# Spreading VectorE's side work and three transfers over the slots of an attention loop in a post-norm decoder layer

### Which function is being tuned?

```python
def attn(x, Wq, Wk, Wv, bq, bk, bv, Wo, bo):
    q = einsum('bse,hed->bhsd', x, Wq) + bq[None, :, None, :]      # k and v likewise
    scores = einsum('bhsd,bhtd->bhst', q, k) / sqrt(64)
    attn = softmax(where(causal, scores, -inf), axis=-1)
    out = einsum('bhst,bhtd->bhsd', attn, v)
    return out.transpose(0, 2, 1, 3).reshape(B, S, 16 * 64) @ Wo + bo

def ffn(x, kernel, input_scale, kernel_scale, bias):               # x in bfloat16
    x_q = (x / input_scale).astype(float8_e4m3fn)
    k_q = (kernel / kernel_scale).astype(float8_e4m3fn)
    return (x_q @ k_q * (input_scale * kernel_scale)).astype(bfloat16) + bias

x = layernorm(x + attn(x, ...))
x = layernorm(x + xattn(x, ctx, ctx, ...))
x = layernorm(x + ffn(x, ...))
```

### What was edited?

- The ten operations that prepare the feed-forward weights (`ffn_weights`), before one block late in slot LAST - 4 = 27, are done in nine pieces, one a slot in slots 21 to 29, between the second group of maxima and `low_half(u + 2, 0)`.
- VectorE's low half of the next sequence's x, before one operation of 512 columns after slot 2 of a sequence, is done in four of 128 columns in its slots 2 to 5, at that same place; ScalarE's high half comes one slot earlier for all but the first such split.
- At the start, the second part of x's first low half goes from GpSimd to VectorE.
- The transfer of x in natural layout (1 MB) becomes eight, one a slot; that of the output weights (512 KB) becomes four.

```diff
--- before.py
+++ after.py
@@ -39,7 +39,7 @@
     f32, f32r, bf16, i32 = mybir.dt.float32, mybir.dt.float32r, mybir.dt.bfloat16, mybir.dt.int32
     ALU, ACT, AX = mybir.AluOpType, mybir.ActivationFunctionType, mybir.AxisListType
     LAST = UNITS - 1
-    LOADS = 16 * len(consts)
+    LOADS = 16 * len(later)
     ctx = ExitStack()
     with ctx:
         sb = lambda name, shape, dt=f32: ctx.enter_context(nc.sbuf_tensor(name, shape, dt))
@@ -235,7 +235,7 @@
                     elif b == 0:
                         pe.wait_ge(w_lo_out, p + 1)
                     elif p == 0:
-                        pe.wait_ge(x_lo_out, b + 2)
+                        pe.wait_ge(x_lo_out, 2 + NT * b)
                     if v:
                         pe.wait_ge(ql_out, v)
                         pe.wait_ge(kl_out, v)
@@ -394,7 +394,7 @@
             act.wait_ge(const_in, CONSTS)
             for u in range(-2, LAST):
                 slot(u)
-                if u % PAIRS == 2 and u // PAIRS + 1 < B:
+                if u % PAIRS == 1 and u > 0 and u // PAIRS + 1 < B:
                     split_x(u // PAIRS + 1)
             steps["scalar"] = exponentials, reciprocal, carry
 
@@ -402,10 +402,12 @@
         def _(dve):
             V = nc.vector
 
-            def split_x(b):
+            def split_x(b, i):
+
                 dve.wait_ge(x_hi_out, b + 2)
-                xs = slice(b * S, (b + 1) * S)
-                V.tensor_tensor(x_lo[:, xs], x_t[:, b, :], x_hi[:, xs].bitcast(f32), ALU.subtract).then_inc(x_lo_out, 1)
+                xs = slice(b * S + i * T, b * S + (i + 1) * T)
+                V.tensor_tensor(x_lo[:, xs], x_t[:, b, i * T:(i + 1) * T], x_hi[:, xs].bitcast(f32), ALU.subtract
+                                ).then_inc(x_lo_out, 1)
 
             def maxima(v, k):
                 dve.wait_ge(max_done, 3 * v + k + 1)
@@ -433,6 +435,10 @@
                 if has(u + 1):
                     maxima(u + 1, 0)
                     maxima(u + 1, 1)
+                if 0 <= u % PAIRS - 2 < 4 and u // PAIRS + 1 < B:
+                    split_x(u // PAIRS + 1, u % PAIRS - 2)
+                if 0 <= u - UNITS + 11 < 9:
+                    ffn_weights(u - UNITS + 11)
                 if has(u + 2):
                     low_half(u + 2, 0)
                 if u == LAST - 1:
@@ -441,8 +447,6 @@
                     maxima(u + 1, 2)
                 if has(u + 2):
                     low_half(u + 2, 1)
-                if u == LAST - 4:
-                    ffn_weights()
                 if has(u - 1):
                     inverse(u - 1)
                 if u == LAST - 1:
@@ -473,20 +477,27 @@
                         scalar=mask_s[:, k:k + 1], in1=kept["kx_hi"][:, :, k, :].bitcast(f32), op0=ALU.mult, op1=ALU.subtract)
                 last.then_inc(keys_out, 1)
 
-            def ffn_weights():
-
-                dve.wait_ge(later_in, LOADS)
-                V.reciprocal(kept["sc_r"][:, :], sc_s[:, :]).then_inc(prep, 1)
-                V.tensor_tensor(kept["sc_p"][:, :], sc_s[:, 0:1], sc_s[:, 1:2], ALU.mult).then_inc(prep, 1)
-                V.tensor_copy(kept["neg_sel"][:, :, :], sel_s[:, :].unsqueeze(2).broadcast_to([128, 4, C])).then_inc(prep, 1)
-                dve.wait_ge(prep, 3)
-                V.tensor_scalar(kept["sc_20"][:, :], kept["sc_r"][:, 0:1], 2.0 ** 20, None, ALU.mult).then_inc(prep, 1)
-                V.tensor_scalar(fk_v[:, :], fk_s[:, :], kept["sc_r"][:, 1:2], None, ALU.mult).then_inc(prep, 1)
-                dve.wait_ge(prep, 5)
-                for n, step in enumerate(rounding(V, fk_v[:, :], fk_m[:, :], i32, ALU)):
-                    step().then_inc(prep, 1)
-                    dve.wait_ge(prep, 6 + n)
-                V.tensor_tensor(kept["fkq"][:, :], fk_v[:, :], fk_m[:, :], ALU.add).then_inc(prep, 1)
+            def ffn_weights(n):
+
+                v, m = fk_v[:, :], fk_m[:, :]
+                steps_of = rounding(V, v, m, i32, ALU)
+                if n == 0:
+                    dve.wait_ge(later_in, LOADS)
+                    V.reciprocal(kept["sc_r"][:, :], sc_s[:, :]).then_inc(prep, 1)
+                    V.tensor_tensor(kept["sc_p"][:, :], sc_s[:, 0:1], sc_s[:, 1:2], ALU.mult).then_inc(prep, 1)
+                elif n == 1:
+                    V.tensor_copy(kept["neg_sel"][:, :, :], sel_s[:, :].unsqueeze(2).broadcast_to([128, 4, C])
+                                  ).then_inc(prep, 1)
+                elif n == 2:
+                    dve.wait_ge(prep, 3)
+                    V.tensor_scalar(kept["sc_20"][:, :], kept["sc_r"][:, 0:1], 2.0 ** 20, None, ALU.mult).then_inc(prep, 1)
+                    V.tensor_scalar(v, fk_s[:, :], kept["sc_r"][:, 1:2], None, ALU.mult).then_inc(prep, 1)
+                elif n < 8:
+                    dve.wait_ge(prep, n + 2)
+                    steps_of[n - 3]().then_inc(prep, 1)
+                else:
+                    dve.wait_ge(prep, 10)
+                    V.tensor_tensor(kept["fkq"][:, :], v, m, ALU.add).then_inc(prep, 1)
 
             def first_weights():
                 dve.wait_ge(w_in, 16)
@@ -500,7 +511,13 @@
                 dve.wait_ge(k_done, 1)
                 V.tensor_scalar(k_hi[:, 0, :], aux[1], bias_qk[:, 1, 0:1], None, ALU.add).then_inc(kh_out, 1)
 
+            def first_low_half():
+                dve.wait_ge(x_hi_out, 2)
+                V.tensor_tensor(x_lo[:, FIRST[1]], x_t[:, 0, FIRST[1]], x_hi[:, FIRST[1]].bitcast(f32),
+                                ALU.subtract).then_inc(x_lo_out, 1)
+
             first_weights()
+            first_low_half()
             dve.wait_ge(const_in, CONSTS)
             dve.wait_ge(filled, 1)
             first_keys()
@@ -513,8 +530,6 @@
             low_half(1, 1)
             for u in range(LAST):
                 slot(u)
-                if u % PAIRS == 2 and u // PAIRS + 1 < B:
-                    split_x(u // PAIRS + 1)
             steps["vector"] = (inverse,)
 
         @block.gpsimd
@@ -583,7 +598,7 @@
             def add_bias(b):
 
                 if b == 0:
-                    pool.wait_ge(x_nat_in, 16)
+                    pool.wait_ge(x_nat_in, 16 * 2 * B)
                     pool.wait_ge(bias_out, 1)
                 x = kept["x_s"][:, b, :, :]
                 nc.gpsimd.tensor_tensor(x, x, kept["bias_bc"][:, :].unsqueeze(1).broadcast_to([128, NT, E]), ALU.add
@@ -599,7 +614,6 @@
             nc.gpsimd.memset(ones64[:, :], 1.0)
             nc.gpsimd.memset(shift[:, :, :].bitcast(f32), 0.0).then_inc(filled, 1)
             split_first(0)
-            split_first(1)
             for u in range(-2, LAST):
                 slot(u)
             steps["gpsimd"] = sum_keys, add_bias, product
@@ -639,8 +653,10 @@
                     cross(v - 2)
                 for dst, src in later[v - 1:v] if v else ():
                     sp.dma_start(dst, src).then_inc(later_in, 16)
-                if v == len(later) + 1:
-                    sp.dma_start(kept["x_s"][:, :, :, :], x_nat).then_inc(x_nat_in, 16)
+                if 0 <= v - len(later) - 1 < 2 * B:
+                    b, half = divmod(v - len(later) - 1, 2)
+                    tiles = slice(2 * half, 2 * half + 2)
+                    sp.dma_start(kept["x_s"][:, b, tiles, :], x_nat[:, b, tiles, :]).then_inc(x_nat_in, 16)
             cross(LAST - 1)
             cross(LAST)
 
@@ -1191,7 +1207,10 @@
                                 ("ffn_b", [128, F], bf16)):
             t = ctx.enter_context(nc.sbuf_tensor(name + "_s", shape, dt))
             consts.append(t)
-            later.append((t[tuple(slice(None) for _ in shape)], a[name]))
+            if name == "wo":
+                later += [(t[:, p:p + 2, :], a[name][:, p:p + 2, :]) for p in range(0, PAIRS, 2)]
+            else:
+                later.append((t[tuple(slice(None) for _ in shape)], a[name]))
         consts_in = ctx.enter_context(nc.semaphore("consts_in"))
         f32r = mybir.dt.float32r
         kept = {name: ctx.enter_context(nc.sbuf_tensor(name, shape, dt)) for name, shape, dt in (
```

### Where does the old version spend its time?

One profiled execution on the slowest core, in us unless ns is written; L12 is line 12 of the kernel. 1 busy time (PEld: TensorE's weight loads), 2 busy tenths in 40 slices (PEclk: granted clock), 3 DMA queues, 4 the chain that ended last, 5 costly groups with the idle time before them and its releaser, 6 DMA issues.

```text
span 403.5 us, 11412 instructions
## 1 busy us (share of the span) xinstructions
PE 371.3 (92%) x4374; PEld 271.0 (67%) x4374; DVE 283.2 (70%) x926; ACT 240.9 (60%) x384; POOL 278.4 (69%) x370
## 2 busy tenths in 40 slices
PE   7889999999999999999999996999989999997821
PEld 5767777777766777667776884777777765553310
DVE  3777777777777677787777678665337537689796
ACT  2467677666766667766676664556131446779941
POOL 4499978987877778887788876678755504033775
PEclk9999999999999999999999999899999999999985
DMA  7121131111114111111111110111000000000001
GB/s 254 34 55 22 24 63 17 15 28 28 15 19 119 15 29 18 17 15 19 25 15 15 15 30 1 22 23 13 15 2 15 0 2 2 2 0 2 28 26 52
DMA packets 46853, 11.24 MB, mean 28 GB/s; under 512 B 39376, under 2 KB 45648, under 8 KB 46672
## 3 DMA queue, kind: packets, MB, share of 16 engines
q1 hardware_dynamic: 46656, 10.39, 13.8%
q10 hardware_dynamic: 144, 0.13, 0.1%
HBM read 5.12 MB, written 1.05 MB: 15 GB/s over the span
## 4 chain that ended last, share of the span: by engine, by line
PE 74%; DVE 11%; ACT 5%; issue 5%; DMA 2%; SPq 2%; POOL 0%; POOLq 0%; DVEq 0%; ACTq 0%
PE banks L200 15%; PE banks L167 14%; PE banks L249 9%; PE banks L814 8%; PE banks L221 5%; PE banks L173 5%; PE banks L149 4%; PE banks L858 3%; PE banks L871 2%; DVE unused L419 2%; PE banks L837 2%; DMA shift<-neg_max 2%; PE banks L185 2%; PE banks L794 1%; SPq L625 1%
## 5 line engine op out<-in xcount | busy, mean ns | idle before, releaser
L419 DVE CUSTOM_DVE_ANT_0 unused<-banks,neg_mask 128x512 bf16<-128x512 f32 (+3 forms) x256 | 112.6, 486 | 44.2 <-PE banks L149 43.8
L340 ACT ACTIVATE probs<-banks 128x768 f32<-128x768 f32 (+1 forms) x96 | 84.9, 884 | 65.6 <-PE banks L173 65.4
L200 PE MATMUL banks<-probs,v_nat 128*32 128x512 f32 (+3 forms) x1024 | 74.7, 433 | 0.0
L534 POOL TENSOR_SCALAR_AFFINE_SELECT probs<-probs 128x256 f32<-128x256 f32 x128 | 51.0, 411 | 21.9 <-ACT probs L340 21.4
L555 POOL TENSOR_TENSOR attn_t<-attn_t,r_neg 128x512 f32<-128x512 f32 x32 | 41.2, 1289 | 34.4 <-DMA r_neg<-r_neg 34.4
L200 PEld LDWEIGHTS banks<-probs,v_nat 128*32 128x32 f32 x1024 | 34.3, 110 | 38.1 <-issue 32.1
L1013 POOL TENSOR_TENSOR rstd<-var_e,halves 128x4 f32<-128x4 f32 (+1 forms) x16 | 14.3, 897 | 56.9 <-DVE var_e L1090 56.6
L167 PE MATMUL banks<-q_hi,k_hi 64*128 64x256 f32 (+3 forms) x256 | 44.0, 335 | 1.6 <-ACT probs L340 1.6
L173 PE MATMUL banks<-shift,ones_r 64*128 64x256 f32 (+3 forms) x256 | 42.4, 322 | 2.6 <-DMA shift<-neg_max 2.5
L347 ACT ACTIVATE attn_t<-banks 128x512 f32<-128x512 f32 x32 | 19.1, 597 | 39.4 <-PE banks L200 39.4
L167 PE MATMUL banks<-q_lo,k_hi 64*128 64x256 f32 (+3 forms) x256 | 42.1, 320 | 0.0
(11 more groups left out here) (135 smaller groups left out, 857.3 us busy)
## 6 DMA issues: line engine op xcount, KB each, us to landing
shift<-neg_max SPq DMA_DIRECT2D x256, 0.5 KB, 2.0
r_neg<-r_neg SPq DMA_DIRECT2D x64, 64.0 KB, 2.0
attn_t<-w_qkv SPq DMA_DIRECT2D x1, 1152.0 KB, 6.6
x_s<-x_nat SPq DMA_DIRECT2D x1, 1024.0 KB, 7.0
attn_t<-xT SPq DMA_DIRECT2D x3, 256.0 KB, 6.7
wo_s<-wo SPq DMA_DIRECT2D x1, 512.0 KB, 3.9
out<-y_out SPq DMA_DIRECT2D x2, 256.0 KB, 2.0
out<-y_out SPq DMA_DIRECT2D x4, 128.0 KB, 1.7
```

The lines of the kernel that those rows point to most:

```text
L200: last = mm(o_ps[QUARTER[2 * part + h], j * T:S], v_nat[:, v // 2 % 2, j, v % 2, h * D + part * Q:h * D + (part + 1) * Q], p_of(v, j, h, 0 ...
L340: nc.scalar.activation(probs[:, v % 2, AT[j]:AT[j] + 2 * n].rearrange("p (h s) -> p h s", h=2), st[:, :, 0:n], ACT.Exp, scale=D ** -0.5).t ...
L419: last = V.tensor_tensor_reduce(out=unused[:, h, at:at + n], in0=max_banks(v, k)[:, h, at:at + n], in1=neg_mask[:, S - n:S], scale=-1.0, s ...
L534: return nc.gpsimd.affine_select(out=blk, in_=blk, compare_op=ALU.is_ge, fill=0.0, base=0, pattern=pattern + [[1, T]], channel_multiplier=-1)
```

### How long did it take before?

| what | value |
| --- | --- |
| time, median of 3 runs | 405.13 us (404.32 to 405.29) |
| time of the profiled execution | 405.49 us |
| its span | 403.5 us |
| TensorE (PE) busy | 371.3 us (92%) |
| VectorE (DVE) busy | 283.2 us (70%) |
| GpSimd (POOL) busy | 278.4 us (69%) |
| ScalarE (ACT) busy | 240.9 us (60%) |
| chain that ended last | PE 74%, DVE 11%, ACT 5%, issue 5%, DMA 2%, SPq 2% |

### What did the forecast say?

TensorE was taken to bound the attention part. Terms 3.3 + 1.7 + 1.4 + 1.1 + 0.7 = 8.2 us, less 0.8 us given back, took 7.4 us off 405.1: 397.7 us, range 395.8 to 400.6.

### Did it help?

New time over old: 0.9767, so faster.

| kernel | median | runs |
| --- | --- | --- |
| before | 405.21 us | 404.32 to 405.38, 4 runs |
| after | 395.50 us | 395.06 to 396.26, 4 runs |

The ratio is 0.9767, with a 95% interval of 0.9745 to 0.9788: 2.3% faster, 9.7 us. The forecast was 397.7 us with a range of 395.8 to 400.6 us. The spans of the two traces differ by 403.5 - 393.3 = 10.2 us.

The account below looks back on a forecast made before the run.

Parts of the forecast that it names:

- the feed-forward block is the largest term: VectorE's block of ten operations near 246 us: removes TensorE's 3.3 us wait and about 1.7 us of lowered clock.
- pieces, one a slot, cost nothing: Feed-forward work cut over nine slots: no piece should stop TensorE; q_lo slips about 0.5 us, its user comes later.
- 0.8 us should be given back for new small waits: Allowance for new small waits: 0.8 us taken back from the 8.2 us removed, leaving 7.4 us.
- the waits on the list are the price: TensorE's listed waits sized the terms: 3.3, 1.4, 1.1 and 0.7 us, with 1.7 us of clock added at the block.
- x's low half in one operation, 1.1 us: Whole-width low halves of x on VectorE made the maxima late; cutting them into quarters removes 1.1 us.
- The 1 MB transfer of x ahead of the `shift` rows, 1.4 us: The 1 MB load stood ahead of the shift rows in the queue; parts of 128 KB remove 1.4 us.
- The start, where TensorE waited for GpSimd's low half, 0.7 us: At the start TensorE waited for GpSimd's second low half; VectorE doing it beside the first removes 0.7 us.
- the move into VectorE's gap of 0.75 us ahead of q_lo: Pieces land where VectorE sat idle 0.75 us for q_hi anyway, so q_lo slips only about 0.5 us.
- a quarter, some 0.35 us: Length of one quarter of x's low half on VectorE, some 0.35 us, said to fit the 0.75 us gap.
- 1.21 us for the longest feed-forward operation: Length of the longest feed-forward piece on VectorE, 1.21 us, landing in the idle 0.75 us before q_lo.

### Why the kernel got faster by more than was forecast

The main cause is the cut of VectorE's feed-forward block. Each engine goes through its list in order, so ten preparatory operations in one slot, which nothing needed soon, held back the inverse of the sums by 4.5 us, as VectorE's list in the kernel before shows (first and last operation of the block, and what stood behind it):

```profile
246.01 0.15 DVE L479 RECIPROCAL sc_r<-scales_s 128x2 f32<-128x2 f32 x1
...
250.30 0.29 DVE L489 TENSOR_TENSOR fkq<-fk_v,fk_m 128x128 bf16<-128x128 f32 x1
250.51 0.42 DVE L454 TENSOR_TENSOR banks<-banks,r_near 128x256 f32<-128x256 f32 x1
```

TensorE waited 3.3 us for the inverse, and behind the stall its granted clock was at 0.50, the lower of its two levels (1.2 of 2.4 GHz), for 3.4 of the 6 us that read 0.70 and 0.73. With the block alone put back, the kernel took 401.1 us against 395.5 us: 5.6 us of the 9.7 us. Both halves of the price show in that run: a wait of 3.2 us, and 1.5 us more of slower work behind it. The Trainium skill ("TensorE: Matmul & The Clock Gate", Part 1) states that the clock gate knows two states, idle at 1.2 GHz and busy at 2.4 GHz. The windows here agree: 2 us stretches read 0.50 or 1.00, and a value between them (0.57, 0.65, 0.72) only where the stretch holds a passage from one to the other.

TensorE starts the weighted values of one unit (one pair of heads of one sequence) after another, and the distance between two such starts is what a unit took: 8.14 us where nothing disturbs it. Read so, the kernel before lost 10.2 us against the one after. The forecast had removed 8.2 us: the block is 0.3 us above its term, the transfer of x 0.3 us, x's low half 0.8 us, the start 0.5 us below, and 1.1 us were in no term.

- *That the feed-forward block is the largest term, and that a slower clock belongs to it*: right. The forecast had 3.3 us of wait + 1.7 us of clock = 5.0 us; unit by unit the two traces give 5.3 us. With the block put back the unit lost 4.7 us in the trace, and the median of the kernel rose by 5.6 us.
- *That pieces, one a slot, cost nothing*: right. TensorE's waits after name none of them, and every unit from 10 to 28 takes 8.14 to 8.16 us.
- *That 0.8 us should be given back for new small waits*: wrong, and it moved the forecast from 396.9 to 397.7 us. No unit of the pipeline became slower by more than 0.03 us. The measured time ended 0.3 us below the lower bound; this step and the low half's term, 0.8 us each, are the two that carried the forecast past it.
- *That the waits on the list are the price*: too small. A unit loses more than its named wait: 1.67 us for 1.37 us at the transfer of x, and with the feed-forward operations as two blocks 0.9 us for 0.4 us and 2.5 us for 2.0 us, at a clock of 1.00. Part of this, some 0.15 us, is how the idle time is read: products overlap (each starts 0.12 us after the last and is shown as 0.28 us long), and idle time is counted only from a product's shown end. At the transfer of x the product that waited started 1.64 us after the one before it, 1.52 us late, for 1.37 us of listed idle time. The rest is lost in the next few products. At the block 5.3 us were lost for 3.3 us, some 1.7 us of that by the clock.
- *x's low half in one operation, 1.1 us*: under-sized. Its three units lost 1.9 us together in the trace before: two with listed waits of 0.4 and 0.7 us lost 0.6 and 1.0 us, and one whose wait was too short to be listed lost 0.3 us. With only that part undone the kernel took 397.0 us, 1.5 us more.
- *The 1 MB transfer of x ahead of the `shift` rows, 1.4 us*: the mechanism was right. The traces give 1.7 us; with one transfer again, at a later place in the queue, the kernel took 396.5 us, 1.0 us more.
- *The start, where TensorE waited for GpSimd's low half, 0.7 us*: over-sized. The first weighted values started at 27.69 us, 0.2 us sooner than before (27.87 us). TensorE's wait for GpSimd's low half is gone, but VectorE's k_hi started at 7.93 us, only 0.16 us sooner than before, since in this trace it waited for the mask's transfer: one wait had hidden the next. In the six traces of the experiments, which have the same start, the first weighted values start from 27.42 to 27.93 us, so one trace before doesn't give the gain's size, or that there is one.
- *Not forecast at all*: 0.8 us in units 1, 6 and 24 and 0.35 us in unit 31. In units 1, 6 and 24 the rows of `shift` (the row maxima, carried by small transfers) came late, as at the transfer of x, but by so little that no idle time is listed: the last row's transfer took 3.8, 2.7 and 3.6 us instead of 2.0 us, and TensorE's product started 0.14 us behind its landing. Counting the unit with the transfer of x, the trace before has five units with late rows, the trace after has one, and the experiments have none to two. Unit 1 stood beside the 512 KB transfer of the output weights; in all seven traces with that transfer in parts it took 8.14 to 8.19 us instead of 8.52 us, which fits a gain by the parts, but they were not taken out alone. What held up the other rows isn't shown, so whether fewer late rows belong to the change or to chance stays open; the rows of unit 9 were late in both kernels, 0.3 us each time. The 0.35 us is no chance: unit 31 took 17.12 us before and 16.77 or 16.78 us in all seven others. There a product waits for VectorE's maxima, which began 0.86 us behind the products of cross-attention before and 0.51 us after; why isn't shown.
- *That the move into VectorE's gap of 0.75 us ahead of q_lo (the low half of q) makes the pieces free*: not what counted. With nine pieces at the block's old place, one a slot, the kernel took 395.9 us, within the noise as good as at the new one. With the whole block at the new place it took 402.3 us, worse than at the old one (401.1 us).

The forecast also took a piece's length for its own: "a quarter, some 0.35 us", and 1.21 us for the longest feed-forward operation. Both lengths depend on what GpSimd does meanwhile. VectorE's operations with two inputs in SBUF, and those on a tensor and a constant, were held until GpSimd's addition or multiplication beside them ended; beside its masking operations they were not (0.37 to 0.39 us, before). In the kernel after (VectorE and GpSimd, start, us, engine, line):

```profile
189.51 1.30 POOL L570 TENSOR_TENSOR attn_t<-attn_t,r_neg 128x512 f32<-128x512 f32 x1 [1.31 <-DMA r_neg<-r_neg]
189.52 0.16 DVE L486 RECIPROCAL sc_r<-scales_s 128x2 f32<-128x2 f32 x1
189.59 1.23 DVE L487 TENSOR_TENSOR sc_p<-scales_s 128x1 f32<-128x1 f32 x1
190.74 0.74 DVE L430 SCALAR_TENSOR_TENSOR q_lo<-banks,bias_qk,q_hi 128x512 fp32r<-128x512 f32 x1
```

A product of one column takes 1.23 us, until GpSimd's multiplication of 1.30 us has ended. The reciprocal with one input isn't held, nor is q_lo, whose first input lies in PSUM, wherever it stands (0.74 to 0.75 us); an operation with one tensor of 128 columns and a constant was held too, line 26's for 1.21 us before and 0.82 us after. The twelve quarters of x:

```profile
L409 DVE TENSOR_TENSOR x_lo<-attn_t,x_hi x12: 286/557/1342, 34.3 to 189.3; 128x128 fp32r<-128x128 f32 x12
```

0.29 us (286 ns) alone, 1.34 us beside GpSimd, for a quarter of the columns. So the cut didn't make VectorE's side work shorter; VectorE is busy for 4.2 us more. It made each delay small enough for the slack of its own slot: a wait of up to 1.2 us on GpSimd passes where there are some 1.2 us of slack, once a slot, and a block of ten operations gathers several of them. That is why the block at the new place was longer (6.6 us against 4.5 us). TensorE's wait was hardly longer there (3.5 us against 3.2 us); it was dearer because the clock stayed at half for 6.8 us instead of 3.4 us. The Trainium skill ("GPSIMD Engine Reference", § 1 Specifications) states that GpSimd's SBUF interfaces are shared with VectorE, with contention from VectorE instructions in a 2-port mode or with two SBUF inputs; the one-column product with two SBUF inputs agrees: 1.23 us here, against 0.14 us in the run with the block at the new place, where GpSimd had no work then.

### What carries over to other kernels?

On an in-order engine that feeds the bottleneck, work that nothing needs soon is best given out one operation a slot: its total may grow, as long as each portion stays under the slack of its slot, which is read as the block's delay less the bottleneck's wait (4.5 - 3.3 = 1.2 us here; blocks of 1.7 and 3.3 us at the same place gave waits of 0.4 and 2.0 us, as this slack says, while at the other place it was 6.6 - 3.5 = 3.1 us). Size such a gain by the distance between equal marks on the bottleneck engine, not by the list of waits alone; the list missed what the lower clock added, 0.3 to 0.5 us at each wait, and waits too short to leave idle time. And before a short VectorE operation is priced, look at what GpSimd does beside it.

### What did the runs show of the hardware?

- VectorE and GpSimd held each other up on SBUF data, and the one that started first went ahead: started 0.04 us ahead, x's low half of 512 columns took 0.69 us and GpSimd's addition 1.81 us instead of 1.29 us. Started behind GpSimd's addition, the same low half took 1.03, 1.36 and 1.69 us in the kernel before, and each time it ended 0.55 or 0.56 us behind the end of that addition.
- A stall of 3.2 to 3.5 us of TensorE was followed by stretches at a clock of 0.50; stalls of 1.4 us (the transfer of x, before) and 2.0 us (the second of two blocks) by windows that read 1.00. The stretch at 0.50 lasted 3.4 us in two traces and 6.8 us in the third. With the block put back the clock fell before TensorE's work came back; in the kernel before it fell 1.2 us after that.
- The small transfers of the `shift` rows landed 2.0 us after their issue in the median, but single ones took 3.6 us with no transfer above 32 KB beside them in the queue (units 9 and 24 before, unit 9 after), and TensorE then lost 0.3 us. Why they took that long is open.
